# An attention and feed-forward kernel: a small product moves from VectorE to GpSimd, ScalarE takes side results before transposes, loads are respaced

## The chip, the cores and the metric

The kernel runs on one core of one Trainium2 chip. The metric is the device time of one execution in microseconds. A core has five engines with a queue of instructions each: TensorE (PE in the profile, its weight loads PEld), VectorE (DVE), ScalarE (ACT), GpSimd (POOL) and SyncE (SP, which here issues all DMAs). Each engine works through its queue in order, and semaphores tie the queues together.

## The reference, cut to what matters

```python
# x: 2 x 1024 x 512; 16 heads of 32; all float32
q1, k1, q2, k2, v = (heads(x @ w.T) for w in (q1_w, k1_w, q2_w, k2_w, v_w))
attn1 = softmax(q1 @ k1.T / sqrt(32))
attn2 = softmax(q2 @ k2.T / sqrt(32))
out = (attn1 - lam * attn2) @ v                # lam: one number per head
x = layernorm(x + out @ o_w.T)
w1q, w3q, w2q = (clip(round(w / mean|w|), -1, 1) * mean|w| for w in (w1, w3, w2))   # hidden 1365
x = layernorm(x + (silu(x @ w1q.T) * (x @ w3q.T)) @ w2q.T)
```

Per row of scores, with e1 and e2 the exponentials and s1 and s2 their sums, the kernel needs e1/s1 - lam*e2/s2. It makes the mix e1 + w*e2 with w = s1*(-lam)/s2, transposes it, multiplies it by v, and divides by s1 only at the end.

## The kernel before

The work is cut into 256 **units**: a unit is one head and 128 queries against all 1024 keys. Four heads of one group make four consecutive units; 16 units (4 heads x 4 query tiles) make a step, and there are 16 steps. All engines run a loop over `u`, written out by hand, in which they stand at different units of the same pipeline.

For unit u, for each half a (a=0: first softmax, a=1: second):

- TensorE makes the scores (L435) as soon as ScalarE has read the bank (`exped[a]`); 
- VectorE takes the maximum of the 1024 columns (L817); 
- ScalarE makes the exponentials with their sum (L643), the first sum into `factors`, the second into `sums2`.

In the turn after, VectorE's `invert` (L824 to L828) takes 1/s2 and multiplies s1, 1/s2 and -lam in one reduce (`coef`); GpSimd's `blend_pool` scales e2 by `coef` (L1092) and adds e1 (L1095). Three turns after the scores (`LAG = 3`), TensorE transposes the mix in two halves, `flip` (L448), and ScalarE brings each half out of its bank with `evacuate` (L651, tile `mixT`). TensorE can flip into a bank again only when it is brought out.

Between these, TensorE fills every turn with one **side job**, cut in two parts: in every fourth turn the product with v (L479, then a small transpose L494), otherwise a projection (L422, in the first 97 turns), and from turn 98 on the output projection of a tile of 128 tokens (`out`, L504), six pieces of its hidden layer (`hidden`, L516) and its down projection (`down`, L529). A table `SLOT` gives each turn its job; a feed-forward tile takes 12 turns, and there are 12 of them (t = 0 to 11); the last four tiles come after the loop. The result of the side job of turn u-1 is taken in turn u: first by ScalarE's `scalar_take` (`p_out_hi` L681, `f_th` L703, `rT` L688, `f_y_hi` L695), then by VectorE's `vector_take` (L859; L903 and L906; L867), and the maximum of the next unit stands behind that on VectorE.

In turns 5 to 28 VectorE also sums the magnitudes of the feed-forward weights, in turns 36 to 94 it makes them ternary in 24 chunks (`compare` L944, `make_ternary` L951), which are stored and, at turn 99, read back. SyncE loads projection weights `w` (`load_w`, a ring of three; 5, 6 and 7 stand at turn 0), the stacks of q and k for the next step, one head per turn in the four turns before it (`load_stack`, L1214), and the attention output of a token tile for its side job (`load_tile`).

Of the kernel before, what the change touches and what calls it, by code (L numbers as in the profile page):

```python
# [12 lines left out]
P = 128  # L13
# [218 lines left out]
def main_block(nc, ctx, x, xT, w5, woT, lam, wff, qk, vs, oT, wq, facs, ident, ones, out, psum, proj, tern, tok, ffn):  # L232
# [16 lines left out]
    factors = sb("factors", [P, NG * STEP, 3], F32)  # L249
    sums2 = sb("sums2", [P, SUMS], F32)  # L250
    rsum = sb("rsum", [P, SUMS], F32)
    coef = sb("coef", [P, SUMS], F32)
    lam_raw = sb("lam_raw", [P, H], F32)
# [39 lines left out]
    weighted = sem("a_weighted")  # L293
    weighed = sem("a_weighed")
# [472 lines left out]
    def scalar_program(act):  # L767
# [12 lines left out]
        for u in range(END):  # L780
            if u - 2 in SLOT and SLOT[u - 2][0] == "hidden":
                gate_hi(act, u - 2, *SLOT[u - 2][1:])
            if u - 2 in SLOT and SLOT[u - 2][0] == "pv":
                take_o_hi(act, u - 2, SLOT[u - 2][1])
            for a in range(2):
                if u < UNITS:
                    exponentials(act, u, a)
                if 0 <= u - LAG < UNITS:
                    evacuate(act, u - LAG, a)
                if a == 0:  # L790
                    scalar_take(act, u - 1)
            for w in W_HI_AT.get(u, ()):
                split_w_hi(act, w)
            if u in (FIRST_X1_SLOT - 1, FIRST_X1_SLOT):
                for c in range(2):
                    split_x_hi(act, 2 * (u - FIRST_X1_SLOT + 1) + c)
            for c in range(KC):
                if u == wo_at(c):
                    split_wo_hi(act, c)
            for t in range(NTILE):  # L800
                if u == out_slot(t) + 3:
                    normalise(act, t, 0)
                if u == tile_base(t) + PERIOD + 4:
                    normalise(act, t, 1)
# [15 lines left out]
    def invert(dve, n):  # L820
        m, f = n % SUMS, n % (NG * STEP)
        for a in range(2):
            dve.wait_ge(exped[a], n + 1)
        nc.vector.reciprocal(factors[:, f, 1:2], sums2[:, m:m + 1]).then_inc(inverted2, 1)  # L824
        if n % G == G - 1:
            nc.vector.reciprocal(rsum[:, m - G + 1:m + 1], factors[:, f - G + 1:f + 1, 0]).then_inc(inverted, 1)
        dve.wait_ge(inverted2, n + 1)
        nc.vector.tensor_reduce(coef[:, m:m + 1], factors[:, f, :], axis=AX.X, op=ALU.mult).then_inc(weighted, 1)  # L828
# [9 lines left out]
    def blend_dve(dve, n):  # L838
        dve.wait_ge(weighted, n + 1)
        nc.vector.scalar_tensor_tensor(e[:, n % E_RING, 0, :], e[:, n % E_RING, 1, :], coef[:, n % SUMS:n % SUMS + 1],  # L840
# [100 lines left out]
    def compare(dve, k):  # L941
        w, n = k // TERN_CHUNKS, 3 * TERN_CHUNKS + k
        dve.wait_ge(raw_in[n % 3], 16 * (n // 3 + 1))
        nc.vector.tensor_scalar(tern.below[:], tern.raw[:, n % 3, :], half[:, w, 1:2], None, ALU.is_lt).then_inc(compared, 1)  # L944
# [144 lines left out]
    def blend_pool(pool, n):  # L1089
        k = POOL_UNITS[n + 1]  # L1090
        pool.wait_ge(weighted, n + 1)
        nc.gpsimd.tensor_scalar(e[:, n % E_RING, 1, :], e[:, n % E_RING, 1, :], coef[:, n % SUMS:n % SUMS + 1], 1.0,  # L1092
# [24 lines left out]
    def gpsimd_program(pool):  # L1117
# [10 lines left out]
        nc.gpsimd.tensor_scalar(factors[:, :, 2].rearrange("p (g q h) -> p g q h", g=NG, q=QT),  # L1128
# [161 lines left out]
    def sync_program(sp):  # L1290
# [12 lines left out]
        load_first_stack(sp, 5, 0)  # L1303
        for p in range(6):
            load_first_stack(sp, p, 1)
            if p in (0, 3):
                store_job(sp, 6 + p // 3)
        for u in range(END):
# [23 lines left out]
            for t in range(NTILE):  # L1332
                if u == out_slot(t) - (3 if t else 1):
# [41 lines left out]
def projection_times():  # L1375

    split, load = {}, {}
    for w, (_, _, m) in enumerate(W_LIST):
# [3 lines left out]
        load.setdefault(max(0, first - 6), []).append(w)  # L1382
# [24 lines left out]
def tern_at(k):  # L1407
    return TOTAL_SLOT + 5 + 5 * k // 2
# [64 lines left out]
```

## Time and profile before

| | |
|---|---|
| median of 3 runs | 1305.18 us (1302.41 to 1308.07) |
| the profiled execution | 1297.8 us |
| its span, first to last instruction | 1296.0 us |
| share of the span busy: PE, DVE, ACT, POOL | 92%, 78%, 78%, 75% |
| mean granted TensorE clock | 0.98 |
| DMA over the span | 147 GB/s |

The shares are averages over three stages: a start of some 40 us, 256 turns, and a tail of some 85 us for the last four tiles. A matmul's end is modelled, so that a busy TensorE isn't one at its peak. What a part of the change is worth is read in its stage, from what the engines wait for there.

### The profile page before, as it was taken

What the parts mean: (1) busy time and instruction counts of PE and PEld (TensorE: products, weight loads), DVE (VectorE), ACT (ScalarE), POOL (GpSimd) and SP (SyncE); (2) the same over time, 40 slices, a digit from 0 to 9 for tenths busy, and PEclk for the clock granted to TensorE, in tenths of its full rate; (3) what the DMA queues carried; (4) which work ended last, traced back from release to release, by engine and by line L of the source; (5) the groups of instructions that cost most, each with busy time, mean ns of one, the idle gap of its engine ahead of it and who ended that gap; (6) DMA issues with size and microseconds to landing.
All of it is one profiled execution on the core that took longest, in us unless ns stands there. A gap on an engine that the chain in (4) does not pass through costs nothing.

```text
span 1296.0 us, 30573 instructions
## 1 busy us (share of the span) xinstructions
PE 1198.4 (92%) x11482; PEld 947.7 (73%) x11482; DVE 1005.3 (78%) x1857; ACT 1014.2 (78%) x2009; POOL 975.2 (75%) x649
## 2 busy tenths in 40 slices
PE   9798999899989999689999999999999999998898
PEld 8587787788767777568777777777777777776653
DVE  3488687887979988567888888888888888888543
ACT  3488687877878878578889898898898988998530
POOL 1488587767878888687888888888888888889222
PEclk9799899999999999879999999999999999999999
DMA  7678868685795966917181715253442626160300
GB/s 260 183 224 235 237 193 242 197 216 174 196 267 163 237 228 171 301 41 177 34 180 44 172 56 138 73 130 92 119 119 62 153 54 156 40 157 10 118 1 33
DMA packets 134466, 190.50 MB, mean 147 GB/s; under 512 B 14384, under 2 KB 74800, under 8 KB 133936
## 3 DMA queue, kind: packets, MB, share of 16 engines
q1 hardware_dynamic: 134320, 188.55, 53.3%
q8 instruction: 92, 1.51, 0.5%
q14 instruction: 54, 0.44, 0.1%
HBM read 133.83 MB, written 54.66 MB: 145 GB/s over the span
## 4 chain that ended last, share of the span: by engine, by line
PE 25%; DVE 11%; issue 9%; ACT 8%; DMA 3%; SPq 1%; ACTq 0%; POOL 0%; POOLq 0%; DVEq 0%
DVE nmax L817 6%; PE psum L479 5%; PE psum L435 5%; PE psum L529 4%; PE psum L448 3%; ACT mixT L651 3%; ACT e L643 3%; PE psum L587 3%; PE psum L504 2%; DMA k_st<-qk_parts 2%; PE psum L598 1%; DVE f_half_gate L903 1%; DVE psum L906 1%; ACT f_th L703 1%; DVE f_g_lo L913 1%
## 5 line engine op out<-in xcount | busy, mean ns | idle before, releaser
L817 DVE TENSOR_REDUCE nmax<-psum 128x1 f32<-128x1024 f32 x512 | 623.5, 1218 | 125.2 <-PE psum L435 123.3
L643 ACT ACTIVATE e<-psum,nmax 128x1024 f32<-128x1024 f32 x512 | 573.6, 1120 | 185.6 <-DVE nmax L817 181.3
L1095 POOL TENSOR_TENSOR e<-e 128x1024 f32<-128x1024 f32 x254 | 603.5, 2376 | 21.2
L1092 POOL TENSOR_SCALAR e<-e,coef 128x1024 f32<-128x1024 f32 x254 | 284.2, 1119 | 206.5 <-DVE coef L828 205.5
L435 PE MATMUL psum<-k_st,q_st 96*128 96x512 f32 x1024 | 369.8, 443 | 49.1 <-ACT e L643 30.7
L448 PE MATMUL psum<-ident,e 128*128 128x128 f32 x2048 | 314.4, 276 | 0.1
L448 PEld LDWEIGHTS psum<-ident,e 128*128 128x128 f32 x2048 | 249.8, 142 | 83.7 <-issue 23.2
L651 ACT ACTIVATE mixT<-psum 128x512 f32<-128x512 f32 x512 | 306.6, 599 | 2.7 <-PE psum L448 2.7
L435 PEld LDWEIGHTS psum<-k_st,q_st 96*128 96x128 f32 x1024 | 169.6, 193 | 103.6 <-ACT e L643 37.4
L479 PE MATMUL psum<-mixT,v_st 128*32 128x128 f32 x4096 | 125.6, 275 | 2.5
L479 PEld LDWEIGHTS psum<-mixT,v_st 128*32 128x32 f32 x4096 | 108.4, 110 | 15.3 <-DVE f_g_lo L913 8.1
L516 PE MATMUL psum<-f_y_hi,f_w 128*128 128x128 f16 x1056 | 103.0, 220 | 16.3 <-DVE o_lo L871 11.0
L643 ACT ACTIVATION_READ_ACCUMULATOR e<-psum,nmax 128x1 f32 x512 | 104.3, 204 | 0.0
L516 PE MATMUL psum<-f_y_lo,f_w 128*128 128x128 f16 x1056 | 102.5, 220 | 0.0
L516 PEld LDWEIGHTS psum<-f_y_hi,f_w 128*128 128x128 f16 x1056 | 71.9, 98 | 28.6 <-DVE o_lo L871 13.6
L422 PE MATMUL psum<-p_x_hi,p_w_lo 128*128 128x512 f32 x256 | 85.9, 421 | 0.0
L422 PE MATMUL psum<-p_x_hi,p_w_hi 128*128 128x512 f32 x256 | 76.9, 420 | 9.5 <-DVE o_lo L871 8.9
L422 PE MATMUL psum<-p_x_lo,p_w_hi 128*128 128x512 f32 x256 | 72.6, 406 | 0.0
L516 PEld LDWEIGHTS psum<-f_y_lo,f_w 128*128 128x128 f16 x1056 | 70.5, 98 | 0.0
L859 DVE SCALAR_TENSOR_TENSOR p_out_lo<-psum,p_out_hi 128x512 fp32r<-128x512 f32 x64 | 44.0, 687 | 27.6 <-ACT p_out_hi L681 27.5
L422 PE MATMUL psum<-p_w_raw,p_x_raw 128*128 128x128 f32 x512 | 62.3, 276 | 0.3 <-DVE o_lo L871 0.3
L422 PEld LDWEIGHTS psum<-p_w_raw,p_x_raw 128*128 128x128 f32 x512 | 59.5, 192 | 1.1 <-DVE o_lo L871 0.8
(109 smaller groups left out, 1267.3 us busy)
## 6 DMA issues: line engine op xcount, KB each, us to landing
k_st<-qk_parts SPq DMA_DIRECT2D x180, 256.0 KB, 6.1
q_st<-qk_parts SPq DMA_DIRECT2D x192, 128.0 KB, 4.2
q_raw<-in_wff SPq DMA_DIRECT2D x48, 352.0 KB, 4.1
qk_parts<-p_out_lo SPq DMA_DIRECT2D x64, 256.0 KB, 3.1
qk_parts<-p_out_hi SPq DMA_DIRECT2D x64, 256.0 KB, 3.6
p_w_raw<-in_w SPq DMA_DIRECT2D x40, 256.0 KB, 4.0
v_st<-v_rows SPq DMA_DIRECT2D x16, 512.0 KB, 4.1
w_ternary<-q_tern SPq DMA_DIRECT2D x24, 176.0 KB, 4.3
```

Of the source, the lines that this page charges most:

```text
L422: last = nc.tensor.matmul(dst, stationary, moving, start=start, stop=stop)
L435: last = nc.tensor.matmul(score_bank[a][:, kb, :], q_st[:, h, a, q * P:(q + 1) * P], k_st[:, h, a, kb * 512:(kb + 1) * 512], start=True, s ...
L448: last = nc.tensor.transpose(flip_bank[t][:, c * P:(c + 1) * P], e[:, n % E_RING, 0, (4 * t + c) * P:(4 * t + c + 1) * P], ident[:])
L479: last = nc.tensor.matmul(pv_bank[h * DH:(h + 1) * DH, :], v_st[:, c, h * DH:(h + 1) * DH], mixT[:, (G * qn + h) % T_RING, c, :], start=c ...
L516: last = nc.tensor.matmul(side_bank(s)[:, m * 256 + f * P:m * 256 + (f + 1) * P], ffn.w13[:, m, c, (2 * g + f) * P:(2 * g + f + 1) * P], y ...
L529: last = nc.tensor.matmul(side_bank(s), gp[:, f, :], ffn.w2[:, f, :], start=f == 0 and gp is ffn.g_hi, stop=f == FC - 1 and gp is ffn.g_lo)
L643: nc.scalar.activation(e[:, n % E_RING, a, :], score_bank[a].rearrange("p b k -> p (b k)"), ACT.Exp, bias=nmax[:, a, n % 2:n % 2 + 1], acc ...
L651: nc.scalar.activation(mixT[:, n % T_RING, 4 * t:4 * t + 4, :], flip_bank[t].rearrange("p (c q) -> p c q", q=P), ACT.Copy).then_inc(evacua ...
L817: nc.vector.tensor_reduce(nmax[:, a, n % 2:n % 2 + 1], score_bank[a], axis=AX.XY, op=ALU.max, negate=True).then_inc(maxed[a], 1)
L859: nc.vector.scalar_tensor_tensor(proj.out_lo[:, p % 2, :], bank, SCORE_SCALE if m % 2 == 0 else 1.0, proj.out_hi[:, p % 2, :].bitcast(F32) ...
L1092: nc.gpsimd.tensor_scalar(e[:, n % E_RING, 1, :], e[:, n % E_RING, 1, :], coef[:, n % SUMS:n % SUMS + 1], 1.0, ALU.mult, ALU.mult).then_in ...
L1095: nc.gpsimd.tensor_tensor(e[:, n % E_RING, 0, :], e[:, n % E_RING, 0, :], e[:, n % E_RING, 1, :], ALU.add).then_inc(blended_pool, 1)
```

## The change

ScalarE's order in a turn changes: `scalar_take` of the side job goes ahead of the evacuation of the first half of the transposes. VectorE's `invert` makes only 1/s2 (now in `coef`); GpSimd multiplies s1 by -lam into a new column `weight`, and its scaling instruction takes two columns, `weight` and `coef`, where it had `coef` and the constant 1.0. For the last two units, which VectorE blends, it makes `weight` itself with one instruction. SyncE issues the loads of weights 5 and 6 earlier, among the loads of the first stacks, and the load of tile 0 three turns ahead of its job where it was one. The ternary chunks stand 9/4 turns apart where they stood 5/2; so the last is made in turn 88 where it was 94. A wait of VectorE on its own earlier instruction is added in `compare`.

```diff
-    factors = sb("factors", [P, NG * STEP, 3], F32)
+    factors = sb("factors", [P, NG * STEP, 2], F32)
...
+    weight = sb("weight", [P, SUMS], F32)
...
             for a in range(2):
                 if u < UNITS:
                     exponentials(act, u, a)
+                if a == 0:
+                    scalar_take(act, u - 1)
                 if 0 <= u - LAG < UNITS:
                     evacuate(act, u - LAG, a)
-                if a == 0:
-                    scalar_take(act, u - 1)
...
-        nc.vector.reciprocal(factors[:, f, 1:2], sums2[:, m:m + 1]).then_inc(inverted2, 1)
+        nc.vector.reciprocal(coef[:, m:m + 1], sums2[:, m:m + 1]).then_inc(inverted2, 1)
...
-        dve.wait_ge(inverted2, n + 1)
-        nc.vector.tensor_reduce(coef[:, m:m + 1], factors[:, f, :], axis=AX.X, op=ALU.mult).then_inc(weighted, 1)
+        if blended_by_vector(n):
+            dve.wait_ge(inverted2, n + 1)
+            nc.vector.tensor_scalar(weight[:, m:m + 1], coef[:, m:m + 1], factors[:, f, 0:1], factors[:, f, 1:2], ALU.mult,
+                                    ALU.mult).then_inc(weighted_dve, 1)
...
+        if k:
+            dve.wait_ge(ternary, k)
...
+        pool.wait_ge(exped[0], n + 1)
+        nc.gpsimd.tensor_tensor(weight[:, m:m + 1], factors[:, f, 0:1], factors[:, f, 1:2], ALU.mult).then_inc(weighted, 1)
         pool.wait_ge(weighted, n + 1)
-        nc.gpsimd.tensor_scalar(e[:, n % E_RING, 1, :], e[:, n % E_RING, 1, :], coef[:, n % SUMS:n % SUMS + 1], 1.0,
+        pool.wait_ge(inverted2, n + 1)
+        nc.gpsimd.tensor_scalar(e[:, n % E_RING, 1, :], e[:, n % E_RING, 1, :], weight[:, m:m + 1], coef[:, m:m + 1],
                                 ALU.mult, ALU.mult).then_inc(weighed, 1)
...
         load_first_stack(sp, 5, 0)
+        load_w(sp, 5)
         for p in range(6):
             load_first_stack(sp, p, 1)
             if p in (0, 3):
                 store_job(sp, 6 + p // 3)
+        load_w(sp, 6)
...
-                if u == out_slot(t) - (3 if t else 1):
+                if u == out_slot(t) - 3:
                     load_tile(sp, t)
...
-    return TOTAL_SLOT + 5 + 5 * k // 2
+    return TOTAL_SLOT + 5 + 9 * k // 4
```

On ScalarE, in a turn whose side job is a piece of the hidden layer, these rows stood before:

```order
L643 ACTIVATE e,factors<-psum,nmax 128x1024
L651 ACTIVATE mixT<-psum 128x512
L703 ACTIVATE f_th<-psum,facs 128x256
L643 ACTIVATE e,sums<-psum,nmax 128x1024
L651 ACTIVATE mixT<-psum 128x512
L710 ACTIVATE f_g_hi<-psum 128x256
```

and these stand there now:

```order
L645 ACTIVATE e,factors<-psum,nmax 128x1024
L705 ACTIVATE f_th<-psum,facs 128x256
L653 ACTIVATE mixT<-psum 128x512
L645 ACTIVATE e,sums<-psum,nmax 128x1024
L653 ACTIVATE mixT<-psum 128x512
L712 ACTIVATE f_g_hi<-psum 128x256
```

The tanh of the side job (`f_th`) has changed places with the first evacuation; nothing else moved.

On GpSimd, where two token tiles meet and it also makes the small numbers of the two normalisations (`veps`, `rstd`, `shift`), these rows stood before:

```order
L1101 TENSOR_TENSOR veps<-mv,eps 128x1
L1103 TENSOR_TENSOR rstd<-veps,expo 128x1
L1105 TENSOR_SCALAR shift<-mv,rstd 128x1
L1092 TENSOR_SCALAR e<-e,coef 128x1024
L1095 TENSOR_TENSOR e<-e 128x1024
```

and these now:

```order
L1111 TENSOR_TENSOR veps<-mv,eps 128x1
L1113 TENSOR_TENSOR rstd<-veps,expo 128x1
L1115 TENSOR_SCALAR shift<-mv,rstd 128x1
L1099 TENSOR_TENSOR weight<-factors 128x1
L1102 TENSOR_SCALAR e<-e,weight,coef 128x1024
L1105 TENSOR_TENSOR e<-e 128x1024
```

One product of 128x1 has been put ahead of every scaling.

On SyncE, in turns 95 to 97, these rows stood before (`q_st` and `k_st` are the stacks of one head, `t_o_hi`, `t_o_lo` and `t_res` are tile 0):

```order
L1214 DMA q_st<-qk_parts 32x2x512 x3
L1214 DMA k_st<-qk_parts 32x2x1024 x3
L1242 DMA w_ternary<-q_tern 128x704
L1181 DMA qk_parts<-p_out_lo 128x512
L1181 DMA qk_parts<-p_out_hi 128x512
L1214 DMA q_st<-qk_parts 32x2x512 x3
L1214 DMA k_st<-qk_parts 32x2x1024 x3
L1255 DMA t_o_hi<-o_T 128x4x128
L1255 DMA t_o_lo<-o_T 128x4x128
L1256 DMA t_res<-in_x 128x512
```

and these now:

```order
L1224 DMA q_st<-qk_parts 32x2x512 x3
L1224 DMA k_st<-qk_parts 32x2x1024 x3
L1265 DMA t_o_hi<-o_T 128x4x128
L1265 DMA t_o_lo<-o_T 128x4x128
L1266 DMA t_res<-in_x 128x512
L1191 DMA qk_parts<-p_out_lo 128x512
L1191 DMA qk_parts<-p_out_hi 128x512
L1224 DMA q_st<-qk_parts 32x2x512 x3
L1224 DMA k_st<-qk_parts 32x2x1024 x3
```

Tile 0 has moved ahead of the stack of the fourth head, and the last store of a ternary chunk is no longer there but some turns earlier.

## Rows read from the trace of the kernel before

**Rows 1.** The page: span, and the two groups of GpSimd's blend.
```profile
span 1296.0 us, 30573 instructions
...
L1095 POOL TENSOR_TENSOR e<-e 128x1024 f32<-128x1024 f32 x254 | 603.5, 2376 | 21.2
L1092 POOL TENSOR_SCALAR e<-e,coef 128x1024 f32<-128x1024 f32 x254 | 284.2, 1119 | 206.5 <-DVE coef L828 205.5
```

**Rows 2.** Busy time by stage: window, its length, then each engine, clock, DMA.
```profile
60.00:520.00 460.00, 432.11 (x3704) 356.74 (x3704) 382.58 (x616) 364.12 (x702) 362.19 (x212) 0.99 0.74 211
520.00:600.00 80.00, 64.07 (x586) 50.90 (x585) 51.38 (x100) 57.59 (x114) 56.66 (x39) 0.85 0.61 173
600.00:1210.00 610.00, 577.87 (x6516) 456.70 (x6515) 513.91 (x1043) 548.70 (x1122) 521.27 (x353) 1.00 0.41 101
```

**Rows 3.** Waits of the whole run: us in total, times, longest.
```profile
DVE f_half_gate L903 <- ACT f_th L703: 25.7, 71, 0.4
...
PE psum L435 <- DMA k_st<-qk_parts: 14.9, 10, 4.2
```

**Rows 4.** The chain that ended last, through one hidden-layer turn.
```profile
809.14 1.14 DVE nmax L817
...
811.51 0.49 ACT mixT L651
812.00 0.37 ACT f_th L703
...
812.85 0.43 DVE psum L906
813.28 1.14 DVE nmax L817
```

**Rows 5.** The same chain where it stays on TensorE.
```profile
827.63 1.39 PE psum L504 x6
829.02 0.46 PE psum L435 x2
829.49 0.44 PE psum L448 x4
```

**Rows 6.** Timeline of ScalarE at the end of a hidden-layer turn: start, length, instruction.
```profile
796.80 0.66 ACT L651 ACTIVATE mixT<-psum 128x512 f32<-128x512 f32 x1
...
797.28 0.45 ACT L710 ACTIVATE f_g_hi<-psum 128x256 f16<-128x256 f32 x1
...
797.96 1.11 ACT L643 ACTIVATE e<-psum,nmax 128x1024 f32<-128x1024 f32 x1 [0.23 <-DVE nmax L817]
```

**Rows 7.** Timeline of the small instructions, on GpSimd and on VectorE.
```profile
783.57 0.19 POOL L1101 TENSOR_TENSOR veps<-mv,eps 128x1 f32<-128x1 f32 x1
...
783.84 0.55 POOL L1103 TENSOR_TENSOR rstd<-veps,expo 128x1 f32<-128x1 f32 x1
...
798.17 0.15 DVE L824 RECIPROCAL factors<-sums 128x1 f32<-128x1 f32 x1
...
798.36 0.16 DVE L828 TENSOR_REDUCE coef<-factors 128x1 f32<-128x3 f32 x1
```

**Rows 8.** Timeline of the first turns: SyncE, ScalarE, TensorE.
```profile
43.99 1.37 SPq L1158 DMA_DIRECT2D p_w_raw<-in_w  x3
...
48.35 0.63 ACT L670 ACTIVATE p_w_hi<-p_w_raw 128x512 fp32r<-128x512 f32 x1 [8.87 <-DMA p_w_raw<-in_w]
...
50.22 1.19 PE L435 MATMUL psum<-k_st,q_st 96*128 96x512 f32 x2 [5.88 <-ACT e L643]
```

**Rows 9.** Timeline of SyncE and TensorE at turns 97 and 98.
```profile
526.64 0.38 SPq L1255 DMA_DIRECT2D t_o_hi<-o_T  x1
...
528.66 0.51 SPq L1256 DMA_DIRECT2D t_res<-in_x  x1
...
536.41 2.04 PE L504 MATMUL psum<-f_wo_hi,t_o_hi 128*128 128x512 f32 x4 [7.68 <-issue]
```

**Rows 10.** VectorE's ternary instruction: ns, shortest, median, longest.
```profile
L951 DVE SCALAR_TENSOR_TENSOR q_tern<-q_raw,half,q_below x24: 937/1461/2604, 226.8 to 510.6; 128x704 f16<-128x704 f32 x24
```

More of the change, by code:

```diff
@@ L293, in main_block @@
     weighted = sem("a_weighted")
+    weighted_dve = sem("a_weighted_dve")
     weighed = sem("a_weighed")
@@ L838, in blend_dve @@
     def blend_dve(dve, n):
-        dve.wait_ge(weighted, n + 1)
-        nc.vector.scalar_tensor_tensor(e[:, n % E_RING, 0, :], e[:, n % E_RING, 1, :], coef[:, n % SUMS:n % SUMS + 1],
+        dve.wait_ge(weighted_dve, n + 1 - POOL_UNITS[n + 1])
+        nc.vector.scalar_tensor_tensor(e[:, n % E_RING, 0, :], e[:, n % E_RING, 1, :], weight[:, n % SUMS:n % SUMS + 1],
                                        e[:, n % E_RING, 0, :], ALU.mult, ALU.add).then_inc(blended_dve, 1)
@@ L1090, in blend_pool @@
         k = POOL_UNITS[n + 1]
+        m, f = n % SUMS, n % (NG * STEP)
+        pool.wait_ge(exped[0], n + 1)
+        nc.gpsimd.tensor_tensor(weight[:, m:m + 1], factors[:, f, 0:1], factors[:, f, 1:2], ALU.mult).then_inc(weighted, 1)
         pool.wait_ge(weighted, n + 1)
-        nc.gpsimd.tensor_scalar(e[:, n % E_RING, 1, :], e[:, n % E_RING, 1, :], coef[:, n % SUMS:n % SUMS + 1], 1.0,
+        pool.wait_ge(inverted2, n + 1)
+        nc.gpsimd.tensor_scalar(e[:, n % E_RING, 1, :], e[:, n % E_RING, 1, :], weight[:, m:m + 1], coef[:, m:m + 1],
                                 ALU.mult, ALU.mult).then_inc(weighed, 1)
@@ L1127, in gpsimd_program @@
         pool.wait_ge(lam_in, 16)
-        nc.gpsimd.tensor_scalar(factors[:, :, 2].rearrange("p (g q h) -> p g q h", g=NG, q=QT),
+        nc.gpsimd.tensor_scalar(factors[:, :, 1].rearrange("p (g q h) -> p g q h", g=NG, q=QT),
                                 lam_raw[:].rearrange("p (g h) -> p g h", g=NG).unsqueeze(2).to_broadcast([P, NG, QT, G]),
@@ L1381, in projection_times @@
         first = JOB_SLOT[W_FIRST[w]]
-        load.setdefault(max(0, first - 6), []).append(w)
+        if w > 6:
+            load.setdefault(max(0, first - 6), []).append(w)
         if m < MATS:
```

## The prediction, made before the changed kernel ran

> **What bounds the kernel now.** I read the busy shares by stage first, then TensorE's gaps in the timeline, then the chain that ended last. The stages differ. In the projection stage TensorE is busy for 432.11 of 460 us, so only 27.9 us are open there, and of all its waits 14.9 us are waits for stacks of k by DMA, nearly all in this stage [rows 2, 3]. Between 520 and 600 us it works for only 64.07 of 80 us, at a mean granted clock of 0.85 [rows 2]. In the feed-forward stage it has 577.87 of 610 us [rows 2]. No engine is the bound by itself there: where the side job is an output or down projection, the chain stays on TensorE, two halves of 0.46 + 0.44 + 1.39 us, 4.6 us a turn [rows 5]; where it is a piece of the hidden layer, the chain goes round ScalarE and VectorE, maximum, exponential, evacuation, tanh, two gate products, next maximum, 813.28 - 809.14 = 4.14 us a turn [rows 4]. So the reader should price each edit by stage: something taken off VectorE or ScalarE counts only in the second kind of turn.
>
> Two stalls stand outside the pattern. In the first turns ScalarE waits 8.87 us for projection weights, issued at 43.99 us behind all the first stacks, and TensorE stands for 5.88 us [rows 8]. At turn 98 TensorE stands for 7.68 us ahead of tile 0's output projection, whose three loads were issued from 526.64 to 528.66 us [rows 9].
>
> **The edits one by one.**
>
> *Weights 5 and 6 earlier.* Weight 5 now goes ahead of the second pair of heads and of two stores, 22 issues; at 1.37 / 3 = 0.46 us each [rows 8] it arrives some 10 us sooner, and the 5.88 us stall goes. Its price is 0.46 us for every stack issue behind it, and the second pair's stacks become the next thing that is late: their last issue ended just ahead of 43.99 us, and nothing lands at once. So the gain lies between 3 and 7 us: the stall, less a shorter wait for a stack, plus matmuls that no longer run slowly behind the stall (the two at 50.22 us took 1.19 us, where the chain has 0.46 us for the same two [rows 5, 8]). I take **6 us**.
>
> *Tile 0 two turns earlier.* In the new order it stands ahead of one head's stack and of the projection store, and the ternary stores are over by then. Two turns are some 9 us, more than the 7.68 us, so the stall goes, and with it part of the low clock that follows it (0.85, [rows 2]). Behind the loads the fourth head's stack waits for three issues, 2.4 us by their spacing (526.64 to 529.17); it is needed three turns later. Bounds: 5 us, if that stack is late by most of 2.4 us, and 11 us. I take **9 us**.
>
> *Ternary chunks closer.* The same 24 pairs of instructions, in 54 turns instead of 60: nothing is added, six turns are relieved, the others carry a ninth more. Zero, as long as VectorE has room there (382.58 of 460 us busy, [rows 2]). The added wait in `compare` is on something a turn old: zero.
>
> *The product moves to GpSimd.* VectorE loses 0.19 us a unit (798.17 to 798.36, [rows 7]), 254 times, 48 us of its busy time; but the pair stands where it waits for the scores of the second half in most turns, so I give it nothing by itself. GpSimd gets a product of 128x1. Its nearest row is the 128x1 product for the normalisation, 0.19 us, whose dependent follows 0.27 us after its start [rows 7]: 0.27 x 254 = 69 us of GpSimd. That is covered twice: it waits only for the first half's exponentials, and GpSimd idles 206.5 / 254 = 0.81 us a unit ahead of the scaling [rows 1], against 0.27. And the scaling is released 0.19 us earlier. Without cover (GpSimd behind) each unit costs it 0.27 us. The scaling with two columns has no row. Its bounds are the same instruction with one column, 1.12 us, and a two-input instruction of the same size, 2.38 us [rows 1]; it still streams one tensor, so I take 1.12 us. GpSimd's turn is then 0.27 + 1.12 + 2.38 + gaps of 0.1 = 3.87 us, against hidden-layer turns of 4.14 us. It has become the closest follower, but isn't the bound.
>
> *The side result ahead of the evacuation.* The evacuation is on the chain for 0.49 us, straight ahead of the tanh [rows 4]. Swapped, this chain closes in 4.14 - 0.49 = 3.65 us. It doesn't get there: ScalarE itself is idle for only 0.23 us of such a turn [rows 6], so in a packed turn 0.23 us is the gain. Per tile I count two packed turns (0.23 each) and a group of a values turn with two hidden-layer turns where ScalarE comes in with slack (0.49 for the first, about 0.25 for the others): 1.2 us of 12 turns. The five or so turns that stay on TensorE gain nothing. VectorE's waits for the tanh agree in size: 25.7 us in 71 waits [rows 3]. Twelve tiles: **14 us**; the bounds are 0.5 us a tile, 6 us, and TensorE's idle time, (610 - 577.87) / 12 = 2.7 us a tile, 32 us. In the projection stage the same swap takes 0.49 us from the chain over `p_out_hi`, but a projection turn costs TensorE the same 4.6 us as an output projection (the same twelve matmuls), and the stacks are not loaded faster: of the 27.9 us open, at most 27.9 - 14.9 = 13 us can come back. I take **9 us**, bounds 2 and 13.
>
> Sum: 6 + 9 + 14 + 9 = 38 us. The profiled execution's own time is 1297.8 us, its span 1296.0 us [rows 1]; 1297.8 - 38 = 1259.8. It lies 0.57% under the median of the runs, so in terms of that median 1259.8 x 1305.18 / 1297.8 = **1267 us**.
>
> The trace shows what loads GpSimd against VectorE: the ternary instruction takes 0.94 us at its shortest, 1.46 in the median and 2.60 at its longest [rows 10], in a stage in which GpSimd is busy too. The Trainium skill (SBUF — State Buffer, section "SBUF: two separate sides") says that VectorE, with two SBUF inputs, and GpSimd take a port pair as an exclusive lock, each for the whole instruction. By this rule every added GpSimd product is one more holder, and the denser chunks meet more of them; by the rule the sum for the projection stage would be smaller, by the rival below; by the row alone it stays.
>
> **The rivals.**
>
> *TensorE waits for the late evacuation (18%).* The first flip of the next turn needs the bank that is now freed 0.4 to 0.5 us later. In turns where TensorE comes to that flip directly behind ScalarE, it stands for that long, and what the side result gains is given back. Against it: in a hidden-layer turn TensorE has 4.14 us for two halves of scores and flips (1.8 us, [rows 5]) and 32 short matmuls. If it holds, the swap is worth 3 us in all and the loads 15: 1297.8 - 18, or 1287 us by the median.
>
> *The lock (6%).* If each ternary instruction goes from its median to its longest, 24 x (2.60 - 1.46) = 27 us of VectorE; half of it on the path would take the 9 us of the projection stage and 5 more: 1281 us.
>
> *GpSimd becomes the bound: slower (6%).* Its work per tile is 12 x 3.87 us and two normalisations of three small instructions, some 1.1 us each (0.27, 0.55 [rows 7] and a third like the first), 48.6 us, against some 51 us now (610 / 12). Each 0.1 us more for a scaling with two columns adds 1.2 us a tile. At 1.3 us the stage is back where it was; the 15 us from the loads are eaten at about 1.4 us. From there it is slower, at 1.5 us by some 15 us (1320), at the upper bound of 2.38 us by far over 200 us.
>
> *More is freed than I count (15%).* TensorE's idle time is halved and more: 24 us in the feed-forward stage, 13 in the projection stage, 6 and 11 at the stalls: 1297.8 - 54, or 1251 us.
>
> *Nothing measurable (3%).* The stacks take up what the loads give: 1300 us.
>
> **How the numbers follow.** My own case has 52%, from 1256 to 1280 us. The rivals above and below give the rest. From 1244 to 1291 us leaves out the slower cases, the unchanged one, and the tail of the faster one, about 18%. A measurement of this kernel tells 0.5% (6.5 us) from no change. Faster by more: 52 + 18 + 6 + 15 and a remainder, less the cases that end near 1300, 0.89; within it 0.05; slower 0.06.
>
> **What would show it.** Right: no wait of 8 us for `p_w_raw`, no gap ahead of tile 0's first L504, VectorE's waits for the tanh nearly gone, hidden-layer turns of 3.9 to 4.0 us, the scaling still at 1.12 us, and GpSimd some 60 us busier. Wrong: a scaling above 1.3 us; flips that wait for `mixT` by more than 0.3 us each; stacks that are late by more than now.

## The result, and the profile after

The changed kernel takes 1294.28 us (median of 5 runs, 1293.27 to 1298.74); the kernel before, run beside it, takes 1304.59 us (1302.41 to 1308.07). The ratio is 0.9929 [0.991, 0.9949]: 0.7% faster, about 10 us, where 38 were forecast. A second measurement of the same kernel gave 0.9889 [0.9867, 0.9911] (e14_changed below), so the change is worth 9 to 14 us. The profile below is of the slowest of its five runs, 1298.74 us, and that of before is one of the kernel's fastest; the two spans (1296.8 and 1296.0 us, [rows 1]) therefore hide the gain, and the two traces can be compared only stage by stage. TensorE's product with v stands in every fourth turn, so its start marks the turns. In us, from the start of the span to turn 7, then between turns, then to the end:

| profile | to turn 7 | 7 to 95 | 95 to 103 | 103 to 255 | rest |
|---|---|---|---|---|---|
| before, 1297.8 us | 78.1 | 438.6 | 42.7 | 647.8 | 88.8 |
| changed, 1298.74 us | 75.1 | 446.9 | 40.2 | 641.7 | 92.9 |
| changed again (e14_changed), 1285.38 us | 74.1 | 438.4 | 38.7 | 641.6 | 90.8 |

The gain stands in three stages in both profiles of the changed kernel: the start, the turns around tile 0, and the feed-forward turns. From turn 7 to turn 95 there is none, and there one kernel's two profiles differ by 8.4 us.

The page of the changed kernel, its span, and its groups of GpSimd's blend:

```profile
span 1296.8 us, 30850 instructions
...
PE 1202.6 (93%) x11482; PEld 948.6 (73%) x11482; DVE 975.3 (75%) x1603; ACT 1008.8 (78%) x2009; POOL 1051.0 (81%) x903
...
L1105 POOL TENSOR_TENSOR e<-e 128x1024 f32<-128x1024 f32 x254 | 603.5, 2376 | 21.2
L1102 POOL TENSOR_SCALAR e<-e,weight,coef 128x1024 f32<-128x1024 f32 x254 | 304.8, 1200 | 113.7 <-DVE coef L826 98.6
...
L1099 POOL TENSOR_TENSOR weight<-factors 128x1 f32<-128x1 f32 x254 | 65.3, 257 | 13.8 <-ACT e L645 13.8
```

The scaling takes 1.20 us, where it took 1.12 [rows 1]. GpSimd has 304.8 - 284.2 = 21 us more from that and 65 from the new product, and its idle time ahead of the scaling fell from 206.5 to 113.7 us: over the whole run the cover that the prediction counted on was used, and not used up.

Its busy time by stage, in the columns of [rows 2]:

```profile
60.00:520.00 460.00, 431.53 (x3606) 354.32 (x3605) 368.54 (x515) 359.18 (x690) 390.99 (x300) 0.97 0.73 208
520.00:600.00 80.00, 65.21 (x665) 51.30 (x664) 52.24 (x87) 61.44 (x121) 65.77 (x58) 0.94 0.67 188
600.00:1210.00 610.00, 579.68 (x6533) 458.77 (x6532) 496.52 (x903) 544.51 (x1127) 555.29 (x496) 1.00 0.42 102
```

TensorE's share rose by 1.8 us in 610 in the feed-forward stage and by 1.1 us in the middle window, and not at all in the projection stage. Two of its waits, in the columns of [rows 3]:

```profile
PE psum L437 <- DMA k_st<-qk_parts: 22.5, 12, 4.0
...
ACT p_w_hi L672 <- DMA p_w_raw<-in_w: 1.7, 1, 1.7
```

ScalarE's 8.87 us for a projection weight [rows 8] are down to 1.7, and VectorE's waits for the tanh are gone from the list. But the waits for stacks of k grew from 14.9 [rows 3] to 22.5 us. TensorE's timeline, first turns and turns 96 to 99:

```profile
38.08 1.22 PE L437 MATMUL psum<-k_st,q_st 96*128 96x512 f32 x2 [3.22 <-DMA q_st<-qk_parts]
...
46.85 0.74 PE L437 MATMUL psum<-k_st,q_st 96*128 96x512 f32 x2 [0.46 <-DMA k_st<-qk_parts]
...
51.28 0.73 PE L437 MATMUL psum<-k_st,q_st 96*128 96x512 f32 x2 [2.32 <-DMA q_st<-qk_parts]
...
535.42 1.17 PE L506 MATMUL psum<-f_wo_hi,t_o_hi 128*128 128x512 f32 x4 [0.53 <-issue]
...
541.01 0.73 PE L437 MATMUL psum<-k_st,q_st 96*128 96x512 f32 x2 [3.97 <-DMA k_st<-qk_parts]
```

Both long stalls are gone: the 5.88 us [rows 8] became 0.46 and 2.32 us for stacks, and the 7.68 us ahead of tile 0 [rows 9] became 0.53. Behind tile 0, though, TensorE now stands 3.97 us for the fourth head's stack.

### The profile page after: what moved, and what is told of

It is laid out like the page before. It is cut to its first block, busy times and chain, and to the rows that moved or that the text cites. A ratio compares the mean times of both kernels' runs of the same rounds, so it can differ in the third digit from the quotient of the medians.

```text
span 1296.8 us, 30850 instructions
## 1 busy us (share of the span) xinstructions
PE 1202.6 (93%) x11482; PEld 948.6 (73%) x11482; DVE 975.3 (75%) x1603; ACT 1008.8 (78%) x2009; POOL 1051.0 (81%) x903
## 4 chain that ended last, share of the span: by engine, by line
PE 54%; issue 10%; DMA 10%; DVE 9%; ACT 8%; SPq 6%; POOL 1%; ACTq 0%; DVEq 0%; POOLq 0%
PE psum L437 12%; PE psum L424 11%; PE psum L450 9%; PE psum L481 8%; DMA k_st<-qk_parts 7%; DVE nmax L819 4%; PE psum L531 4%; SPq L1224 4%; ACT e L645 3%; PE psum L518 3%; PE psum L589 3%; ACT mixT L653 2%; PE psum L506 2%; PE psum L600 1%; PE psum L559 1%
## 5 line engine op out<-in xcount | busy, mean ns | idle before, releaser
L645 ACT ACTIVATE e<-psum,nmax 128x1024 f32<-128x1024 f32 x512 | 582.4, 1137 | 191.0 <-DVE nmax L819 187.7
L437 PE MATMUL psum<-k_st,q_st 96*128 96x512 f32 x1024 | 368.0, 441 | 46.4 <-DMA k_st<-qk_parts 22.5
L1102 POOL TENSOR_SCALAR e<-e,weight,coef 128x1024 f32<-128x1024 f32 x254 | 304.8, 1200 | 113.7 <-DVE coef L826 98.6
L653 ACT ACTIVATE mixT<-psum 128x512 f32<-128x512 f32 x512 | 317.7, 621 | 3.7 <-PE psum L450 3.7
L645 ACT ACTIVATION_READ_ACCUMULATOR e<-psum,nmax 128x1 f32 x512 | 112.9, 220 | 0.0
L518 PEld LDWEIGHTS psum<-f_y_hi,f_w 128*128 128x128 f16 x1056 | 74.5, 98 | 18.1 <-DVE o_lo L875 11.9
L1099 POOL TENSOR_TENSOR weight<-factors 128x1 f32<-128x1 f32 x254 | 65.3, 257 | 13.8 <-ACT e L645 13.8
L424 PEld LDWEIGHTS psum<-p_x_hi,p_w_hi 128*128 128x128 f32 x256 | 45.0, 193 | 21.6 <-DVE o_lo L875 12.2
```

Of the source, the lines that this page charges most:

```text
L424: last = nc.tensor.matmul(dst, stationary, moving, start=start, stop=stop)
L437: last = nc.tensor.matmul(score_bank[a][:, kb, :], q_st[:, h, a, q * P:(q + 1) * P], k_st[:, h, a, kb * 512:(kb + 1) * 512], start=True, s ...
L518: last = nc.tensor.matmul(side_bank(s)[:, m * 256 + f * P:m * 256 + (f + 1) * P], ffn.w13[:, m, c, (2 * g + f) * P:(2 * g + f + 1) * P], y ...
L645: nc.scalar.activation(e[:, n % E_RING, a, :], score_bank[a].rearrange("p b k -> p (b k)"), ACT.Exp, bias=nmax[:, a, n % 2:n % 2 + 1], acc ...
L653: nc.scalar.activation(mixT[:, n % T_RING, 4 * t:4 * t + 4, :], flip_bank[t].rearrange("p (c q) -> p c q", q=P), ACT.Copy).then_inc(evacua ...
L1099: nc.gpsimd.tensor_tensor(weight[:, m:m + 1], factors[:, f, 0:1], factors[:, f, 1:2], ALU.mult).then_inc(weighted, 1)
```

## The experiments

Each kernel was timed beside the kernel before on the same chip; ratios are to that kernel, and an interval that holds 1 shows no difference. "Whole swap" is the changed order of ScalarE in every turn, "hidden swap" the same in those turns alone that take a piece of the hidden layer.

| kernel | what it has | median us | ratio |
|---|---|---|---|
| e1_product | product on GpSimd alone | 1307.91 | 1.0013 [0.9999, 1.0028] |
| e9_two_columns | scaling with `coef` and a column of ones | 1306.44 | 1.0025 [1.0008, 1.0042] |
| e12_one_small | one unused 128x1 product a unit | 1307.3 | 1.0025 [1.001, 1.0039] |
| e10_three_small | three of them | 1355.43 | 1.0376 [1.0353, 1.0398] |
| e2_order | whole swap alone | 1301.39 | 0.996 [0.9943, 0.9976] |
| e7_hidden | hidden swap alone | 1299.61 | 0.9944 [0.9925, 0.9963] |
| e19_projection_swap | swap in projection turns alone | 1302.3 | 0.9985 [0.997, 1.0001] |
| e5_w56 | weights 5 and 6 alone | 1297.7 | 0.9954 [0.9936, 0.9972] |
| e6_spacing | 9/4 spacing alone | 1303.91 | 0.9983 [0.9963, 1.0002] |
| e3_loads | weights, tile 0, spacing | 1294.74 | 0.992 [0.9889, 0.9951] |
| e4_no_product | e3 and whole swap | 1290.19 | 0.9875 [0.9852, 0.9897] |
| e15_no_product | the same again | 1292.65 | 0.9901 [0.9873, 0.9929] |
| e14_changed | the changed kernel again | 1290.58 | 0.9889 [0.9867, 0.9911] |
| e8_loads_hidden | e3 and hidden swap | 1290.08 | 0.9885 [0.9866, 0.9905] |
| e17_loads_hidden | the same again | 1291.41 | 0.9898 [0.9879, 0.9918] |
| e13_no_spacing | e8 with 5/2 spacing | 1296.56 | 0.9945 [0.9925, 0.9966] |
| e16_tile_at_92 | e8, tile 0 six turns ahead | 1285.06 | 0.9856 [0.9832, 0.9879] |
| e18_all_tile_92 | e16 and product on GpSimd | 1287.79 | 0.9875 [0.9853, 0.9898] |

### ScalarE's order: e2_order, e7_hidden, e19_projection_swap

e2_order is the kernel before with

```diff
+                if a == 0:
+                    scalar_take(act, u - 1)
                 if 0 <= u - LAG < UNITS:
                     evacuate(act, u - LAG, a)
-                if a == 0:
-                    scalar_take(act, u - 1)
```

> The kernel before with ScalarE's new order alone. Theory A: 23 us faster (14 in the feed-forward stage, 9 in the projection stage). Theory D (the first flip waits for the evacuation that is now late, the side result's gain is given back): within 5 us of before, turns of the hidden layer at 4.1 us still, and waits of TensorE for mixT up by about as much.

e7_hidden and e19_projection_swap do this only where the side job is of one kind (`"hidden"` here, `"projection"` there):

```diff
+                early = a == 0 and u - 1 in SLOT and SLOT[u - 1][0] == "hidden"
+                if early:
+                    scalar_take(act, u - 1)
                 if 0 <= u - LAG < UNITS:
                     evacuate(act, u - LAG, a)
-                if a == 0:
+                if a == 0 and not early:
                     scalar_take(act, u - 1)
```

> The kernel before, with the side result ahead of the evacuation only in turns that take a hidden-layer piece; everywhere else the old order. Theory D (where the chain stays on TensorE, the late evacuation holds up its flips, 0.38 us of 51.1 a tile): twice the gain of the whole swap in the feed-forward stage, tiles of 50.4 us (50.75 with the whole swap, 51.1 before), and 8 us faster than before in all. Theory G (the give-back has to do with something else in those turns): tiles of 50.75 us, 5 us faster.

> The kernel before with the side result ahead of the evacuation in projection turns alone. Theory A (that of the prediction): 9 us faster, 0.7%. Theory J (a projection turn costs TensorE 4.6 us of its own and pays for a late evacuation as much as VectorE gains): within 0.2% of before; tiles of 51.1 us in the feed-forward stage as before.

The product with v stands in every fourth turn, so TensorE's timeline of it measures three stretches of four turns to 0.1 us. Kernel before:

```profile
785.01 1.95 PE L479 MATMUL psum<-mixT,v_st 128*32 128x128 f32 x64
...
802.44 1.96 PE L479 MATMUL psum<-mixT,v_st 128*32 128x128 f32 x64
...
818.93 1.95 PE L479 MATMUL psum<-mixT,v_st 128*32 128x128 f32 x64
...
836.12 1.95 PE L479 MATMUL psum<-mixT,v_st 128*32 128x128 f32 x64
```

e2_order, whole swap:

```profile
789.13 1.95 PE L479 MATMUL psum<-mixT,v_st 128*32 128x128 f32 x64
...
806.35 1.95 PE L479 MATMUL psum<-mixT,v_st 128*32 128x128 f32 x64
...
822.31 1.95 PE L479 MATMUL psum<-mixT,v_st 128*32 128x128 f32 x64
...
839.88 1.96 PE L479 MATMUL psum<-mixT,v_st 128*32 128x128 f32 x64
```

e7_hidden, hidden swap:

```profile
783.36 1.95 PE L479 MATMUL psum<-mixT,v_st 128*32 128x128 f32 x64
...
800.58 1.95 PE L479 MATMUL psum<-mixT,v_st 128*32 128x128 f32 x64
...
816.72 1.95 PE L479 MATMUL psum<-mixT,v_st 128*32 128x128 f32 x64
...
833.91 1.30 PE L479 MATMUL psum<-mixT,v_st 128*32 128x128 f32 x40
```

Before: 17.43 + 16.49 + 17.19 = 51.11 us a tile. Whole swap: 17.22 + 15.96 + 17.57 = 50.75. Hidden swap: 17.22 + 16.14 + 17.19 = 50.55. (The changed kernel, at this place: 17.23 + 16.05 + 17.51 = 50.79; in most of its tiles the second stretch is 15.92.) The whole swap frees 0.21 and 0.53 us in the two stretches with hidden-layer turns and gives 0.38 back in the third, where the down and output projections stand. The hidden swap doesn't give those 0.38 back, but frees only 0.21 and 0.35 in the other two: 0.2 us a tile between the two kernels, 2.4 us in all, which their whole times don't tell apart. How the third stretch loses, the two timelines show. Kernel before, ScalarE and TensorE after a product with v:

```profile
823.94 0.59 ACT L651 ACTIVATE mixT<-psum 128x512 f32<-128x512 f32 x1
...
824.18 0.82 PE L435 MATMUL psum<-k_st,q_st 96*128 96x512 f32 x2
...
824.83 0.60 PE L448 MATMUL psum<-ident,e 128*128 128x128 f32 x4
```

e2_order, the same place:

```profile
827.48 0.38 ACT L695 ACTIVATE f_y_hi<-psum 128x256 f16<-128x256 f32 x1
...
827.56 0.81 PE L435 MATMUL psum<-k_st,q_st 96*128 96x512 f32 x2
...
827.75 0.61 ACT L651 ACTIVATE mixT<-psum 128x512 f32<-128x512 f32 x1
...
...
828.50 0.63 PE L448 MATMUL psum<-ident,e 128*128 128x128 f32 x4
```

Before, the evacuation starts ahead of the scores and the flip follows them at +0.65 us; now it starts behind two side results (`rT` and `f_y_hi`), is over at 828.36, and the flip comes at +0.94. In a turn that TensorE bounds, these 0.29 us are lost. What caps the other turns shows in e7_hidden's chain that ended last, in two groups of hidden-layer turns:

```profile
792.66 1.07 PE psum L516 x16
793.73 0.52 PE psum L435 x2
...
794.37 0.63 PE psum L448 x4
795.00 0.89 PE psum L516 x16
795.89 0.51 PE psum L435 x2
796.40 0.44 PE psum L448 x4
...
809.65 0.36 ACT f_th L703
810.01 0.49 ACT mixT L651
810.50 0.49 ACT e L643
```

In the first group the chain is now on TensorE: 0.89 + 0.51 + 0.44 = 1.84 us for a half, 3.7 us for a turn and more where a piece is longer. The second group is still ScalarE's, tanh first. From one tanh to the next, hidden-layer turns took 4.13 to 4.18 us before and 3.75 to 3.96 us in e7_hidden. The group of turns had less of it: the second tanh of the first group comes 13.69 us after the product with v, where it was 14.53, but the next product with v comes only 0.21 us sooner, at the end of TensorE's own chain. The prediction had weighed TensorE's room in these turns only against the late flip, not as the next bound. In the projection stage the swap is worth 0.15%, no more than noise, and from turn 7 to turn 95 e19_projection_swap's profile has 440.1 us against 438.6. VectorE's waits for `p_out_hi`, between 60 and 520 us, fell from 8.9 to 2.1 us, but TensorE's idle time there was not theirs: 13.2 us for stacks of k, 9.3 for VectorE's `o_lo` and 5.3 for ScalarE's exponentials, 27.8 of the 27.9 us that were open before. With the swap they are 11.3, 9.2 and 4.5.

### The loads: e5_w56, e6_spacing, e3_loads, e13_no_spacing

e5_w56 moves the two weights, as the change does; e6_spacing has

```diff
-    return TOTAL_SLOT + 5 + 5 * k // 2
+    return TOTAL_SLOT + 5 + 9 * k // 4
```

e3_loads has both and `if u == out_slot(t) - 3:`; e13_no_spacing takes the spacing out of e8_loads_hidden.

> The kernel before with weights 5 and 6 loaded earlier and nothing else. Theory A: 6 us faster, all of it by turn 8 (the profile of the three load edits together shows 5.6 us there), and it stays to the end: 6 us, 0.46%. Theory E (the stages behind give back what the start gains, because the stacks of the next step come no faster): under 3 us.

> The kernel before with the ternary chunks 9/4 turns apart and nothing else. Theory A: 0 us. Theory F (the load edits' missing 5 us went here: denser chunks slow turns 56 to 88 by some 4 us, and the six relieved turns give 3 us back): 0 to 3 us slower, with turns 56 to 88 about 4 us longer.

> The kernel before with the loads alone: weights 5 and 6 earlier, tile 0 three turns ahead, chunks 9/4 turns apart. Theory A: 15 us faster (6 at the start, 9 at turn 98). Theory E (the projection stage gives it back, since its stacks and chunks come no faster from memory): 3 to 10 us faster, with longer waits for k_st.

> Weights 5 and 6 and tile 0 earlier, the swap in hidden-layer turns alone, chunks still 5/2 turns apart, VectorE's product left as before. The last chunk is then stored in the turn in which tile 0 is loaded, and SyncE waits for that store with a stack behind it. If the denser chunks cost what theory F says (some 3 us by turn 96) and the wait of SyncE is short, this equals the same kernel with chunks 9/4 turns apart (1290 us) or is up to 3 us faster; if the wait holds up the fourth stack, it is up to 5 us slower.

The weights alone bring 0.46%, 6.0 us by the ratio (3.6 to 8.3 by its interval); turn 7 comes 4.4 us sooner, at 73.7 for 78.1 us. All loads bring 10.4 us, so tile 0 and spacing have 4.4 between them, where the prediction had 9. That is a difference of two wide intervals, but the profiles agree: from turn 95 to turn 103 the kernel before takes 42.7 us and e3_loads 39.9. The spacing alone is within the noise. But without it the early tile is worth less: e13_no_spacing is 0.6% slower than e8_loads_hidden. They were measured on different chips; their intervals don't meet. The load of tile 0 waits until all ternary chunks are stored, and in e13_no_spacing SyncE stands 7.2 us for the last of these stores, with the fourth head's stack behind it; TensorE then stands 2.85 us ahead of tile 0 and 3.96 us for that stack, and turns 95 to 103 take 44.0 us, against 40.5 in e8_loads_hidden.

### Where tile 0's gain went: e8, e17, e16

e8_loads_hidden joins e3_loads and the hidden swap; e17_loads_hidden is the same kernel again, and e16_tile_at_92 loads tile 0 ahead of all four stacks instead of three:

```diff
-                if u == out_slot(t) - 3:
+                if u == out_slot(t) - (3 if t else 6):
```

> The three load edits and the swap in hidden-layer turns alone, VectorE's product left as before. If the gains add: 10 us (loads) and 8 us (theory D), 18 us faster than before, and some 3 us faster than loads with the whole swap (which was 1.25% under before).

> The fastest so far again (three load edits, swap in hidden-layer turns alone, no product on GpSimd), for the same chip as its neighbours: 1.1 to 1.2% faster than before; against e15_no_product it should be 1 to 3 us faster (tiles of 50.56 against 50.76 us, twelve times).

> Loads and hidden-layer swap (the fastest so far) with tile 0 loaded six turns ahead of its job, ahead of all four stacks of the next step. Theory H (SyncE's order is what makes the fourth stack late): the wait of 4 to 5 us for k_st at turn 99 goes, 3 to 5 us faster than with tile 0 three turns ahead. Theory I (the transfers of these turns as a whole are what TensorE waits for, wherever tile 0 stands among them): the same time, the wait only moves to another stack.

e17_loads_hidden, SyncE and TensorE around tile 0:

```profile
521.23 0.51 SPq L1259 DMA_DIRECT2D t_res<-in_x  x1
...
522.88 2.58 SPq L1217 DMA_DIRECT2D q_st<-qk_parts  x3
525.51 2.17 SPq L1217 DMA_DIRECT2D k_st<-qk_parts  x3
...
530.53 1.16 PE L504 MATMUL psum<-f_wo_hi,t_o_hi 128*128 128x512 f32 x4
...
536.73 1.22 PE L435 MATMUL psum<-k_st,q_st 96*128 96x512 f32 x2 [4.60 <-DMA k_st<-qk_parts]
```

e16_tile_at_92, on the same chip:

```profile
514.81 1.45 SPq L1217 DMA_DIRECT2D q_st<-qk_parts  x3
516.31 1.40 SPq L1217 DMA_DIRECT2D k_st<-qk_parts  x3
...
522.22 0.73 PE L435 MATMUL psum<-k_st,q_st 96*128 96x512 f32 x2 [2.27 <-DMA k_st<-qk_parts]
...
524.59 2.06 PE L504 MATMUL psum<-f_wo_hi,t_o_hi 128*128 128x512 f32 x4
...
527.66 0.73 PE L435 MATMUL psum<-k_st,q_st 96*128 96x512 f32 x2 [0.40 <-DMA k_st<-qk_parts]
```

With tile 0 between the third and fourth stack, the fourth stack's last issue ends at 527.68 us, and TensorE has it 9.05 us later, at 536.73, after 4.60 us of waiting. With the tile further ahead the same stack takes as long, 9.95 us from 517.71 to 527.66, but is issued in time: the wait is 0.40 us. So it is the issue that came late, and by more than the tile's own loads: the six loads of the stack took SyncE 4.8 us to issue (2.58 + 2.17), where they take 2.9 us without the tile (1.45 + 1.40); the kernel before has 3.0 us, the changed kernel 4.8. The kernel with the tile further ahead is 1291.41 - 1285.06 = 6.4 us faster, 4.9 of them between turns 95 and 103 (41.1 and 36.2 us). So much of the tile's gain had been given back by the stack behind it. The wait for the third head's stack stays, 1.90 and 2.27 us. e16_tile_at_92 is the fastest of all kernels here, 1.4% under the kernel before.

### The product on GpSimd: e1, e9, e12, e10

e1_product is the kernel before with the product's part of the diff above. The others keep VectorE's reduce and add to GpSimd

```diff
-        nc.gpsimd.tensor_scalar(..., coef[:, n % SUMS:n % SUMS + 1], 1.0,
+        nc.gpsimd.tensor_scalar(..., coef[:, n % SUMS:n % SUMS + 1], ones[:, 0:1],
```

(e9_two_columns), or a product that nothing uses, once (e12_one_small) or three times one after the other (e10_three_small):

```diff
+        nc.gpsimd.tensor_tensor(weight[:, n % SUMS:n % SUMS + 1], factors[:, n % (NG * STEP), 0:1], factors[:, n % (NG * STEP), 2:3], ALU.mult).then_inc(idle_product, 1)
```

> The kernel before with the product edit alone (GpSimd makes s1 times -lambda, the scaling takes two columns, VectorE makes only the reciprocal; with it the added wait in compare). Theory A (that of the prediction): hidden under GpSimd's idle time, 0 us against before. Theory B (GpSimd's longer turn counts): the profile after has 1.20 us for the scaling where it was 1.12 and 0.26 us mean for the product, so 0.35 us a unit; where the flips wait for the blend this costs 5 to 20 us, most of it in the projection stage. Theory C (relief of VectorE counts): 3 to 10 us faster.

> The kernel before, with the scaling on GpSimd taking two columns, `coef` and a column of ones, where it took `coef` and the constant 1.0. It isolates the 0.08 us that the changed kernel's scaling is longer (1.12 to 1.20). Theory B: 0.08 us a unit, hidden in the feed-forward stage; at most 1.5 us in the projection stage, so unchanged in all.

> The kernel before, with one product of 128x1 on GpSimd ahead of every scaling whose result nobody uses (the scaling has one column, VectorE makes its own product). Theory B: a third of what three such products cost in the projection stage (13.7 us there), so 3 to 6 us slower, nothing in the feed-forward stage (12 x 3.87 us of GpSimd fit into tiles of 51.1). Theory A: 0.

> The kernel before, with three products of 128x1 on GpSimd ahead of every scaling whose result nobody uses (VectorE's own product stays, the scaling has one column). It triples the cost of the moved product. Theory B (GpSimd's longer turn costs in the projection stage, where VectorE and GpSimd hold each other up, and is hidden in the feed-forward stage): 5 to 20 us slower in the projection stage and, at 0.8 us more a turn, GpSimd fills tiles of 51 us as well (12 x 4.4 + 2 = 55 us a tile), so 40 us slower there. Theory A (hidden below GpSimd's idle time of 0.81 us a unit): within 5 us.

GpSimd's instructions of e9_two_columns (ns, shortest, median, longest):

```profile
L1092 POOL TENSOR_SCALAR e<-e,coef,ones x254: 1187/1199/1222, 42.8 to 1208.1; 128x1024 f32<-128x1024 f32 x127
```

So the second column alone makes the scaling 0.08 us longer. Edits of this size are at the limit of what can be measured: +0.13%, with 1 just inside its interval, and twice +0.25%, with 1 just outside, each 2 to 4 us, while the tile period stayed at 51.1 us in all three. What they cost falls outside the steady feed-forward stage. From turn 7 to turn 95 their profiles have 445.2, 445.1 and 452.6 us; but kernels without a longer GpSimd turn have 437.4 to 444.7 us there, so the place is likely and not shown. e10_three_small puts the bound where the prediction saw it, by its waits over the whole run:

```profile
PEld psum L450 <- POOL e L1104: 122.1, 121, 2.3
PE psum L450 <- POOL e L1104: 73.2, 97, 1.9
```

TensorE, which had never waited for the blend, now does in nearly half of the units. Three products of 0.27 us with 1.12, 2.38 and gaps of 0.15 make 4.46 us a unit, 12 of them and the normalisations 56 us; 54.7 us a tile were measured. With one product and the longer scaling this sum gives 48.6 + 12 x 0.08 = 49.6 us, under the 50.55 us to which the swap brought the tile: GpSimd is not yet the bound, by one us a tile.

### The product within the changed kernel: e4, e15, e14, e18

e4_no_product and e15_no_product are the changed kernel without the product's part, e14_changed is the changed kernel, and e18_all_tile_92 is e16_tile_at_92 with that part.

> The changed kernel without the product edit (order and loads). If the product costs what theory B says, this is 5 to 20 us faster than the changed kernel (1275 to 1289 us); by theory A it is the same as the changed kernel, 1294 us; by theory C slower than that.

> The changed kernel itself again, beside the next one on the same chip. If the product costs what the first comparison says, this is 0.4 to 0.7% slower than the kernel without it; if that was the chip and the hour, within 0.2% of it.

> The changed kernel without the product edit, again: 1.1 to 1.3% faster than before, and 5 to 8 us faster than the changed kernel if theory B holds (GpSimd's longer turn costs in the projection stage). 0 to 2 us if the product is hidden there too.

> Product on GpSimd, the load edits with tile 0 six turns ahead, swap in hidden-layer turns alone. By the last comparison (the changed kernel with and without the product: the same) 1.3 to 1.5% faster than before, like the same kernel without the product. If GpSimd's longer turn shows once TensorE's stall is gone, 1.0 to 1.2%.

e4_no_product at 0.9875, against the changed kernel's first 0.9929, read as if the product cost 0.5%. On one chip, e14_changed and e15_no_product gave 0.9889 and 0.9901: no difference. e18_all_tile_92 against e16_tile_at_92, each by its ratio on its own chip, gave +0.2%, with intervals that overlap. So the reading fell: no cost of the product within the changed kernel is shown, though these intervals would not show one under some 0.3%, and most of those 0.5% lay between one measurement and the next.

## Why the prediction was wrong

- **Weights 5 and 6: 6 us. Right.** Measured alone: 6.0 us, 3.6 to 8.3 by the interval, 4.4 of them by turn 7. The stall went and a shorter one for the second pair's stacks took its place, 2.32 us, as said.
- **Tile 0: 9 us. The size was wrong, 2 to 4 were had** (4.4 with the spacing, by the ratios; 42.7 to 40.2, 38.7 and 39.9 us from turn 95 to 103, in the two profiles of the changed kernel and in e3_loads). The step that failed: "Behind the loads the fourth head's stack waits for three issues, 2.4 us by their spacing (526.64 to 529.17); it is needed three turns later." It left out that such a stack has some 9 us from its last issue to its use (9.05 and 9.95 us), two turns of the three: even with the tile out of the way TensorE waited 0.40 us for it, so that no delay was free. And the delay was more than 2.4 us, because its own issues stretched too (4.8 us for six, where 2.9). TensorE waited 3.97 us for it in the changed kernel, 4.60 in e17_loads_hidden and 5.10 in e3_loads. The lower bound of 5 us was the nearest, and still a little high.
- **The swap in the feed-forward stage: 14 us. The size was wrong, 4 to 6 were had** (0.36 us a tile in e2_order and 0.3 to 0.45 in the changed kernel, by 12 tiles; 647.8 to 641.7 and 641.6 us from turn 103 to 255). The mechanism was there: VectorE's waits for the tanh vanished, and hidden-layer turns went from 4.14 us to between 3.75 and 3.96, near the 3.9 to 4.0 that it gave as a sign. The step that failed was the count of 1.2 us a tile, above all "a group of a values turn with two hidden-layer turns where ScalarE comes in with slack (0.49 for the first, about 0.25 for the others)". What the tanh gained in a group did not reach the product with v that closes it: TensorE's own 3.7 us and more, and ScalarE's queue, came next, and even without the loss in the third stretch a tile had 0.56 us (e7_hidden). (The addends, 2 x 0.23 + 0.49 + 2 x 0.25, make 1.45 us and not 1.2.) And "the five or so turns that stay on TensorE gain nothing" should have been: they lose 0.38 us a tile between them. This is the first rival's mechanism, at a chance of 18%; its 3 us for the swap and 15 for the loads were nearer than the forecast.
- **The swap in the projection stage: 9 us. Wrong, nothing is shown.** e19_projection_swap: -0.15%, with 1 inside its interval. The step that failed: "the same swap takes 0.49 us from the chain over `p_out_hi`". The prediction took 9 out of 13 us of TensorE's idle time without a row that tied any of it to `p_out_hi`; the waits there were for stacks, for `o_lo` and for exponentials, and they stayed.
- **Spacing: zero. Right for it alone** (e6_spacing, 0.9983 with 1 inside its interval), but it is a condition for tile 0's gain.
- **The product: zero. Right as far as the runs can tell,** some 0.3%. The scaling's 1.12 us was off by 0.08 us, hidden in the feed-forward stage. GpSimd still idles 113.7 us ahead of it, which bore out the cover.
- **The lock rival.** It did not come: VectorE's 24 ternary instructions took 33.7 us before and 34.9 in the changed kernel, not 27 us more.
- **GpSimd as the bound.** It did not come either, and e10_three_small bears out its sum by tiles. Its last figure doesn't follow from its own rule: at 2.38 us the feed-forward turns would lose (2.38 - 1.3) x 144 = 156 us, which is not "by far over 200 us".

Sum by the runs: 6 + 4 + 4 + 0 = 14 us, at the upper end of the 9 to 14 measured. The range ended at 1291 us, since the first rival was priced with the full 15 us of the loads. Rival and mis-sized tile together lay outside it, with 1294.28 us; the second measurement, 1290.58 us, lies at its edge.

What stays open is why the changed kernel gave 0.9929 once and 0.9889 once, while the medians of the kernel before stayed within 0.2% (1303.29 to 1305.79 us). The profiles show where: of the 13.2 us between the spans of the changed kernel's two profiles, 8.4 lie between turn 7 and turn 95 (446.9 and 438.4 us). Over all kernels here that stretch varied from 437.4 to 452.6 us, and one profile can't resolve an edit of a few us in this stage.

## What to carry to other kernels

Before a link is taken out of a chain, add up the other engines' chains, for the same turn and for the whole group that ends in a common instruction, and take the gain only down to the next of them: here the tanh came 0.84 us sooner and the product behind it 0.21 us. Then go through the turns that another engine bounds and price there what the reordering makes late. An engine's idle time bounds a gain, but isn't evidence that an edit reaches it. When a load is moved ahead of others in a full queue, the one behind it can inherit the stall; compare its new issue, plus the time that such a load takes to land, with the turn that needs it, and put the moved load ahead of the whole group that is due together, as e16_tile_at_92 did for 6 us.

## What the runs showed of the hardware

A second column as operand makes GpSimd's 128x1024 scaling longer, 1.12 to 1.20 us (e9_two_columns, 254 of each). A dependent chain of 128x1 products costs GpSimd 0.27 us a link, 0.19 of them busy (e10_three_small, starts at 782.09, 782.36 and 782.63 us).

SyncE's issues of the fourth stack took 0.72 to 0.86 us each behind tile 0 (e17_loads_hidden) and 0.47 to 0.48 without it (e16_tile_at_92). The busy share of the DMA engines doesn't explain it: it was 1.09 from 520 to 530 us in the first and 1.05 from 510 to 520 us in the second. The cause stays open.

The new product takes 0.19 us in the median, but GpSimd's groups of the changed instruction in e1_product, between 230 and 525 us and then between 700 and 1100 us, differ:

```profile
L1099 POOL TENSOR_TENSOR weight<-factors 128x1 f32<-128x1 f32 x58 | 26.8, 462 | 0.0
...
L1099 POOL TENSOR_TENSOR weight<-factors 128x1 f32<-128x1 f32 x93 | 17.9, 193 | 0.0
```

In the first stretch VectorE also makes the ternary weights and splits x into two parts (`p_x_lo`); the mean there is 0.46 us. One of the longest in the changed kernel, 1.18 us for one element a partition, and VectorE's instruction beside it:

```profile
270.79 1.22 DVE L854 TENSOR_TENSOR p_x_lo<-p_x_raw,p_x_hi 128x1024 fp32r<-128x1024 f32 x1
270.88 1.18 POOL L1099 TENSOR_TENSOR weight<-factors 128x1 f32<-128x1 f32 x1
```

They end at 272.01 and 272.06 us. VectorE's ternary instruction has a mean of 1.40 us before and 1.50 in e1_product. The Trainium skill (SBUF — State Buffer, section "SBUF: two separate sides") says that VectorE, with two SBUF inputs, and GpSimd each take the shared port pair for a whole instruction. These rows agree with it: both of VectorE's inputs lie in SBUF, and an instruction of 0.19 us is drawn out to the end of VectorE's. Its price in e1_product is small, 58 x 0.27 = 16 us of an engine that had room in that stage.
